# Node tiles of a graph layer worked off inside its edge loop, and an unread matmul per group left out

**Profile.** How to read it: one execution, slowest core, us unless ns; L and a number is a source line. 1 busy time by engine, 2 the same in 40 slices (tenths; PEclk the granted TensorE clock), 3 DMA queues, 4 the chain that set the end, 5 groups by cost and what they waited for, 6 DMA issues and landing times.

```text
span 2701.4 us, 78594 instructions
## 1 busy us (share of the span) xinstructions
PE 2574.2 (95%) x24792; PEld 1893.4 (70%) x24792; DVE 1576.8 (58%) x4257; ACT 979.5 (36%) x2202; POOL 2051.9 (76%) x1856
## 2 busy tenths in 40 slices
PE   8889999999999999989999999999999999999996
PEld 4344444444444445869999999999999999999982
DVE  3745445444544555536666666666666666666664
ACT  2222222222222222334444444444444444444442
POOL 3777777777777774648888888888888888888884
PEclk5989999999999999989999999999999999999998
DMA  6344443444344442568888888888888888888877
GB/s 189 85 131 111 108 108 104 107 108 107 104 108 108 107 105 67 193 160 143 142 143 143 144 143 143 143 143 143 143 144 142 143 144 143 143 144 143 143 121 191
DMA packets 389986, 356.90 MB, mean 132 GB/s; under 512 B 60576, under 2 KB 340672, under 8 KB 389600
## 3 DMA queue, kind: packets, MB, share of 16 engines
q0 software_dynamic: 150528, 141.40, 35.8%
q1 hardware_dynamic: 234784, 208.90, 27.9%
q10 hardware_dynamic: 4544, 4.93, 0.6%
HBM read 244.78 MB, written 135.90 MB: 141 GB/s over the span
## 4 chain that ended last, share of the span: by engine, by line
PE 61%; POOL 19%; issue 12%; DMA 4%; DVE 2%; ACT 0%; DVEq 0%; SPq 0%; ACTq 0%; POOLq 0%
POOL gat L563 18%; PE ps_o L1000 13%; PE ps_w L988 13%; PE ps_d L1009 10%; PE ps_o L998 9%; PE ps_x L1022 6%; PE ps_x L962 3%; DMA gat<-f,gidx 3%; PE ps_n L839 1%; PE ps_idle L102 1%; PE ps_n L838 1%; PE ps_r L922 1%; DVE feats L1221 1%; PE ps_p L102 1%; DMA tab<-summed,sidx 0%
## 5 line engine op out<-in xcount | busy, mean ns | idle before, releaser
L610 POOL DMA_INDIRECT tab<-summed,sidx x784 | 1219.7, 1556 | 266.6 <-issue 212.4
L563 POOL DMA_INDIRECT gat<-f,gidx x784 | 748.2, 954 | 281.6 <-issue 227.6
L1377 DVE TENSOR_TENSOR prod<-ps_w,xg 128x768 f32<-128x768 f32 x392 | 375.3, 958 | 246.5 <-PE ps_w L988 212.7
L1000 PE MATMUL ps_o<-ro_v,prod 128*128 128x96 f32 x3136 | 479.5, 276 | 0.0
L1000 PEld LDWEIGHTS ps_o<-ro_v,prod 128*128 128x128 f32 x3136 | 414.1, 192 | 0.0
L1216 DVE TENSOR_TENSOR feats<-ps_w,gat 128x512 f32<-128x512 f32 x196 | 135.5, 691 | 421.0 <-DMA gat<-f,gidx 370.1
L988 PE MATMUL ps_w<-hid,wf 64*128 64x128 f32 x4704 | 369.7, 290 | 2.0 <-ACT hid L763 2.0
L762 ACT ACTIVATE xg<-ps_x 128x768 f32<-128x768 f32 x392 | 296.3, 808 | 203.3 <-PE ps_x L1022 197.6
L988 PEld LDWEIGHTS ps_w<-hid,wf 64*128 64x128 f32 x4704 | 294.4, 188 | 70.3 <-issue 44.8
L1009 PE MATMUL ps_d<-msg,same 128*128 128x193 f32 x1568 | 332.6, 334 | 0.7 <-ACT summed L781 0.7
L998 PE MATMUL ps_o<-ro_s,prod 96*128 96x96 f32 x1568 | 330.7, 293 | 0.6 <-DVE msg L1388 0.6
(11 more groups left out here) (208 smaller groups left out, 3042.9 us busy)
## 6 DMA issues: line engine op xcount, KB each, us to landing
src_bc<-in_src_rows SPq DMA_DIRECT2D x196, 256.0 KB
tabw<-feat SPq DMA_DIRECT2D x784, 36.0 KB
ea<-in_ea SPq DMA_DIRECT2D x196, 128.0 KB
feat<-fst SPq DMA_DIRECT2D x25, 576.0 KB, 3.4
hot_dst<-in_dst_rows SPq DMA_DIRECT2D x98, 128.0 KB
gat<-f,gidx POOLq DMA_INDIRECT x784
hot_dir<-sh_rows SPq DMA_DIRECT2D x98, 128.0 KB
dst_bc<-hot_dst SPq DMA_DIRECT2D x196, 64.0 KB
```

Of the source, the lines that this page charges most:

```text
L563: pool.indirect_dma_start(out=gat[:, r % 4, k, :], out_offset=None, in_=t["f0"], in_offset=bass.IndirectOffsetOnAxis(ap=gidx[:, r // 4, at ...
L610: pool.indirect_dma_start(out=t["tabs"][into[k]], out_offset=bass.IndirectOffsetOnAxis(ap=sidx[:, r, k:k + 1], axis=0), in_=summed[:, r, k ...
L1000: last = pe.matmul(ps_o[:, k, 96 + 64 * c:192 + 64 * c], prod[:, ur % 2, k, 1 + c, :], ro_v[:, c, :], start=True, stop=True)
L1377: dve.tensor_tensor(prod[:, r % 2, :, :, :].rearrange("p k c e -> p k (c e)"), ps_w4[:, :, 0:3 * P], xg[:, r // 2, r % 2 * 2:r % 2 * 2 + 2 ...
```

**Old kernel.**

| what | value |
|---|---|
| median of 3 runs | 2699.2 us (2699.08 to 2705.44) |
| profiled execution, its own time | 2703.27 us |
| its span | 2701.4 us |
| PE busy | 2574.2 us (95%) |
| GpSimd busy | 2051.9 us (76%) |
| DVE busy | 1576.8 us (58%) |
| ACT busy | 979.5 us (36%) |
| mean granted clock of TensorE | 0.967 |

**Reference program.**

```python
f = [xs @ Wl1_0, xv @ Wl1_1] * a            # layer 0, per node
w = gelu(gelu(ea8 @ Wfc1) @ Wfc2) @ Wfc3    # per edge
mid = products of w, f[src], edge_attr_4    # per edge
ns = segment_sum(mid, dst)                  # dst sorted: neighbouring nodes
x  = layernorm(x + sc + alpha * (ns @ Wl2)) # alpha = ns @ Wa, per node
skip, s, v = x @ W_skip, x @ W_nl0, x @ W_nl1          # layer 1, per node
tp = products of relu(ea64 @ W_fc1) @ W_fc2, (s, v)[dst], unit(edge_attr_3)
out = segment_sum(tp, src) @ W_out + skip   # src not sorted
x  = layernorm(x + [silu(out_s), gate * out_v])
```

**Modification.**

- In the steps of the first layer's loop, node tile u is updated and its layer norm worked out when step 8(u+1)+5 comes, for the tiles 0 to 22; its transpose, projection, staging and store follow in the next seven steps. Tiles 23 and 24 come after the loop.
- A test of the edges decides on the device, as before, whether the fast path holds; it now also asks that the node tiles be final in those steps.
- The layer norm's root is worked out on DVE from an integer guess and three Newton steps, in place of ACT's Sqrt; staging goes from GpSimd to ACT, straight from PSUM; `fst` has one buffer in place of three.
- The unit edge directions, weights and scalings of the second layer are prepared in early steps of the same loop. One join is left.
- The skip rows stay in SBUF and are added at the end by two matmuls per chunk with the identity, in place of a start value of the first table.
- `idle_matmuls(pe, ps_p, ident, 1)`, whose output nobody reads, is taken out of each step. `ps_h1` and `ps_h2` share a PSUM bank, so that the first matmul of a step waits on `g2_done` in place of `g1_done`.

```diff
+def turn_step(u):
+    return 8 * (u + 1) + 5
+def groups_before(u):
+    return min(8 * (u + 1) + 2, NGRP)
+def tile_at(s, lag, tiles=LOOPED):          # LOOPED = range(0, 23)
+    u, rest = divmod(s - lag - 5, 8)
+    return u - 1 if rest == 0 and u - 1 in tiles else None
...
 # PE, first layer
                 def layer1(u, r, j):
                     pe.wait_ge(ea8_in[r], 16 * (j + 1))
-                    since(pe, g1_done, u)
+                    since(pe, g2_done, u)
...
                             since(pe, part_done, u)
-                            idle_matmuls(pe, ps_p[:, :], ident[:, :], 1)
                             pe.wait_ge(sel_ready, u + 1)
                             pe.wait_ge(prod_done, u + 1)
                             tile_sums(pe, ur, part_ready)
...
+                        v = tile_at(s, 0)
+                        if v is not None:
+                            update(v, ps_nd, groups_before(v))
+                        v = tile_at(s, 3)
+                        if v is not None:
+                            turn(v, ps_nd, tr_done)
+                        v = tile_at(s, 4)
+                        if v is not None:
+                            project(v, ps_nd, xt2_done, y_ready)
                     split_steps(pe, NGRP, 3, step, head=NGRP)
+                    for v in range(LOOPED[-1] + 1, NT):
+                        update(v, node_bank(v), groups_before(v))
+                    for v in range(LOOPED[-1] + 1, NT):
+                        turn(v, node_bank(v), tr_done)
+                        project(v, node_bank(v), xt2_done, y_ready)
...
-                    join(1, ps_h1w, 3)
-                    nodes()
                     pe.wait_ge(w_in4, 16 * (8 + 2 * len(WF2_PARTS)))
+                    join(ps_p, 4)
                     hidden(0, 0, 0)
-                    join(2, ps_idle, 6)
...
 # DVE, first layer
+                def updated(u, bank):
+                    here = xres[:, u, :]
+                    vec = here[:, S:D].rearrange("p (u c) -> p u c", c=3)
+                    dve.wait_ge(r_ready, u + 1)
+                    link(dve.tensor_tensor(alpha, bank[:, S:S + 1], a2_col[:, u:u + 1], ALU.mult))
+                    link(dve.scalar_tensor_tensor(here[:, 0:S], bank[:, 0:S], alpha, here[:, 0:S], ALU.mult, ALU.add))
+                    link(dve.scalar_tensor_tensor(vec, bank[:, 65:161].rearrange("p (c u) -> p u c", c=3), alpha, vec,
+                                                  ALU.mult, ALU.add))
+                    link(dve.bn_stats(bst, here))
+                    link(dve.bn_aggr(mv[:, u, :], bst))
+                    link(dve.tensor_scalar(ntmp[:, 1, u:u + 1], mv[:, u, 1:2], EPS, None, ALU.add))
+                def normalised(u):
+                    var, inv = ntmp[:, 1, u:u + 1], rstd[:, u:u + 1]
+                    link(dve.tensor_scalar(seed[:, 0:1], var.bitcast(I32), 1, None, ALU.logical_shift_right))
+                    link(dve.tensor_scalar(seed[:, 1:2], seed[:, 0:1], -1.0, float(MAGIC), ALU.mult, ALU.add))
+                    guess = seed[:, 1:2].bitcast(F32)
+                    for _ in range(3):
+                        link(dve.scalar_tensor_tensor(half, guess, var, guess, ALU.mult, ALU.mult))
+                        link(dve.tensor_scalar(half, half, -0.5, 1.5, ALU.mult, ALU.add))
+                        link(dve.tensor_tensor(inv, guess, half, ALU.mult))
+                        guess = inv
+                    dve.tensor_scalar(xres[:, u, :], xres[:, u, :], mv[:, u, 0:1], inv, ALU.subtract, ALU.mult).then_inc(x1_done, 1)
...
+                        v = tile_at(s, 0)
+                        if v is not None:
+                            updated(v, ps_nd)
+                        v = tile_at(s, 1)
+                        if v is not None:
+                            normalised(v)
...
 # ACT, first layer
+                    v = tile_at(u, 3)
+                    if v is not None:
+                        turned(v, ps_nd)
+                    v = tile_at(u, 4)
+                    if v is not None:
+                        skipped(v, ps_nd)
+                        rows_out(v, ps_nd)
+                    v = tile_at(u, 5)
+                    if v is not None:
+                        crosses(v, ps_nd)
...
 # DMA queue of SyncE, first layer
+                    v = tile_at(u, 7)
+                    if v is not None:
+                        store_feat(v)
...
 # PE, end stage
-                    for n, part in enumerate((tsum[:, m % 2, :, :], tabs[:, m % RING5, 2, :, :], tabs[:, m % RING5, 3, :, :])):
+                    for n, part in enumerate((skip[:, m * FT:(m + 1) * FT, :], tsum[:, m % 2, :, :],
+                                              tabs[m % RING5][:, 2, :, :], tabs[m % RING5][:, 3, :, :])):
```

More of the change, by code:

```diff
@@ L57 @@
 LOADS_AT = 15
+SH_FROM, SH_ROOT, RO_AT, W4_AT, RO_SCALE = 20, 25, 14, 34, 60
+LOOPED = range(0, 23)
+MAGIC = 0x5F3759DF
 CHUNK = (0, 32, 160)
@@ L142, in gnn_kernel @@
         f1 = sb(top, "f1", [P, NT, D])
+        skip = sb(top, "skip", [P, NT, OW])
         xres = sb(top, "xres", [P, NT, D])
@@ L195, in gnn_kernel @@
             w_v2 = sb(c1, "w_v2", [96, 2, 96])
[L196 to L200, removed]
+            frow = skip[:, :, :].rearrange("p a f -> p (a f)")[:, 0:NT * D].rearrange("p (m a f) -> p m a f", m=NC, a=FT)
+            thr = sb(c1, "thr", [P, NT - 1])
             ps_n = [pb(c1p, f"ps_n{i}", [P, 512]) for i in range(6)]
@@ L250, in gnn_kernel @@
             gidx_done = sem(cs, "gidx_done")
+            xt = sb(c2, "xt", [P, 2, NP + 64])
+            xt_s, xt_v = xt[0:S, 0, 0:NP], xt[0:96, 1, 0:NP]
+            flat = xt[:, :, :].rearrange("p a b -> p (a b)")
+            dirs = flat[0:RP, 0:RT * 3 * P].rearrange("p (a c e) -> p a c e", a=RT, c=3)
+            dsq, dinv, dtmp = (flat[0:RP, (3 + k) * RT * P:(4 + k) * RT * P].rearrange("p (a e) -> p a e", a=RT) for k in range(3))
+            nsq, ntm, nin = (flat[:, k * TILES:(k + 1) * TILES] for k in range(3))
@@ L276, in gnn_kernel @@
[L276 to L279, removed]
+            attr_in, sq_done, root_done = sem(cs, "attr_in"), sem(cs, "sq_done"), sem(cs, "root_done")
+            wn_in2 = sem(cs, "wn_in2")
+            r_ready, x1_done, tr_done, xt2_done, y_ready, y_done = (
+                sem(cs, n) for n in ("r_ready", "x1_done", "tr_done", "xt2_done", "y_ready", "y_done"))
@@ L319, in gnn_kernel @@
             goht_done, gx_ready, gstep, gfeat_done = (sem(cs, n) for n in ("goht_done", "gx_ready", "gstep", "gfeat_done"))
-            tabs = sb(c4, "tabs", [P, RING5, NTAB, FT, OW])
+            tabs_w = sb(c4, "tabs", [P, RING5 - 1, NTAB, FT, OW])
+            f1_flat = f1[:, :, :].rearrange("p a f -> p (a f)")
+            tabs = [tabs_w[:, i, :, :, :] for i in range(RING5 - 1)]
+            tabs += [f1_flat[:, 0:NTAB * FT * OW].rearrange("p (k a f) -> p k a f", k=NTAB, a=FT)]
             tsum = sb(c4, "tsum", [P, 2, FT, OW])
@@ L417, in load @@
                         load_ea8(u + 1, (r + 1) % 2)
-                load_ea8(0, 0)
[L419 to L426, removed]
+                    if u in (W4_AT, W4_AT + 1):
+                        load_fc1(u - W4_AT)
+                    if W4_AT + 2 <= u < W4_AT + 2 + len(WF2_PARTS):
+                        load_fc2(u - W4_AT - 2)
+                    if W4_AT + 12 <= u < W4_AT + 15:
+                        load_out(u - W4_AT - 12)
+                    v = tile_at(u, 7)
+                    if v is not None:
+                        store_feat(v)
+                load_ea8(0, 0)
+                sp.wait_ge(rz, 3)
                 sp.dma_start(r_raw[0:S, 0, 0:S], t["L0_gnn_Wl2_s"][0:S, :]).then_inc(r_in, 16)
@@ L443, in _ @@
[L443 to L477, removed]
+                sp.wait_ge(consts, 1)
+                for a in range(RT):
+                    sp.dma_start(sh_rows[:, a, 0, :], ones[0:RP, :]).then_inc(sh_out, 16)
+                sp.wait_ge(z_ok, 1)
+                split_steps(sp, NGRP, 0, load, 2, head=NGRP)
+                sp.wait_ge(hot_out, 16 * NGRP)
@@ L479, in first_rows @@
+                sp.wait_ge(root_done, 2)
+                load_hot(0, 0)
+                load_hot(1, 1)
+                load_edges(0, 0)
+                load_src(0, 0)
+                for u in range(NT):
+                    if u not in LOOPED or turn_step(u) + 7 >= NGRP:
+                        store_feat(u)
+                sp.wait_ge(tab_out, 16 * NTAB * (NGRP // 2))
+                sp.wait_ge(feat_out, 16 * NT)
                 def first_rows(g):
@@ L667, in _, with scale_updates @@
                 act.activation(w3[:, :], w3raw[:, :], ACT.Copy, scale=1.0 / 8.0).then_inc(w3_ok, 1)
+                def scale_updates():
+                    act.wait_ge(r_in, 16 * 8)
+                    inv = 3072.0 ** -0.5
+                    act.activation(r_s[0:S, 0, :], r_raw[0:S, 0, 0:65], ACT.Copy, scale=inv).then_inc(r_ok, 1)
```

(138 more changed lines are left out.)

387 lines of the change are left out of this document (138 added, 249 removed).

**After the run.** Run time went down by 2.2%.

| | before | after |
|---|---|---|
| median of the runs | 2698.63 us (8 runs) | 2637.76 us (8 runs, 2629.17 to 2646.33) |
| profiled execution, its own time | 2703.27 us | 2641.34 us |
| span of that execution | 2701.4 us | 2639.4 us |

Ratio after to before 0.9778 [0.9759, 0.9796]: 2.2% faster, some 60 us.

A forecast was written before the change was run, and what follows sets the result against it. The prediction took GpSimd's gathers, 5.0 us per group, to bound the first layer. From 2698.63 us before, 110 - 23 = 87 us saved between the layers, less about 4 us given back, led to 2616 us, range 2598 to 2650.

The forecast's parts named there:

- The gathers set the first layer's pace, so the unread matmul frees no time: First layer: GpSimd's four gathers take 5.0 us per group; removing the matmul frees about 1.2 us of PE, no time.
- The tiles fit into the loop: First layer's loop: 23 of 25 tiles fit; each adds 3.6 us DVE, about 3 ACT, 2 PE per 40 us.
- 110 us less 23 us for two tiles behind the loop, 87 saved: Between the layers: the node stage's 110 us shrinks to 23 us serial for the two tiles left, saving 87 us.
- I give back about 4 us: Loss of about 4 us: ten matmuls add skip rows at the end, and stores share DMA engines with gathers.
- the clock stays at 1.2 GHz and PE binds, 2960 us: First layer: without the filler PE takes 6.8 us per group, 350 us more, about 2960 us; slower given 0.06.
- a slowed PE is a busy one: First layer: reason to doubt that the clock stays low; neighbouring stretches are back at 1.00.

**Why the prediction was right, with one term too small.**

The cause of the outcome is the place of the node tiles. Before, 25 tiles were worked off alone between the layers: 125.5 us from the last gather to the second layer's first window matmul. After, 23 tiles are worked off inside the first layer's loop, whose pace the gathers set, and the stretch is 37.3 us long. With ten of the tiles put back behind the loop, and nothing else changed but the banks that they use, the stretch was 86.2 us, 48.9 more, and the kernel took 0.9967 of the time before, in place of 0.9778. (Another 15.0 us of that run lie in the second layer, which took longer in every changed kernel on its chip.)

- **"The gathers set the first layer's pace, so the unread matmul frees no time": right.** With only that matmul taken out of the kernel before, the time was 1.0003 [0.9984, 1.0021] of it; with only that matmul put back into the kernel after, the gathers of the first layer took 1004.7 us from first to last instead of 1003.4.
- **"The tiles fit into the loop": right.** DVE had 3.7 us more work a tile (3.6 predicted), ACT 1.9 (3 predicted), PE 2.3 us by the kernel with the unread matmul put back (2 predicted). With ten tiles fewer in the loop the gathers took 1 us less.
- **"110 us less 23 us for two tiles behind the loop, 87 saved": right.** From the last-but-one tile's update at 1072.6 us to the first window matmul at 1095.1 there are 22.5 us; the whole stretch shrank by 88.2 us. Of the pieces, the update took 1.6 us (2 predicted), the two tiles' DVE work 8.5 us (8), transpose to projection 3.1 us (2), ACT's staging 1.3 us (3), the store 2.8 us (4), and from there to the first window matmul 5.2 us (4). That the sum is so close is in part luck: pieces too long and too short made up for each other.
- **"I give back about 4 us": the term that was too small.** It priced skip matmuls and DMA engines shared with the stores only. Measured were about 26 us, 22 more, and the time came out 22 us above the 2616 predicted: 12.7 us more between first and last gather, 6.5 us in the second layer, 4.6 us at the end, and 2.4 us at the start that vary from run to run whatever the kernel.
- **What the first term of those was: work that the diff moves along with the tiles.** The normalising of the second layer's edge directions left the stage between the layers and became 16.8 us of DVE work in the loop, beside 3.7 us per tile. In its old place it was hidden: the chain that ended last runs through that stage by PE's matmuls and GpSimd's staging and holds no piece of DVE. With the normalising cut to one column and three loads also moved to later steps, the gathers took 993.9 us from first to last; with the loads moved alone, 1000.9. So some 7 of the 12.7 us are the normalising; 2.5 may be the loads, which lies within the 4 us by which single profiles differ; 3.2 remain for the tiles and all else. About half of the 7 us is gathers that took longer while they were issued beside it (2.95 us at most, 0.946 at the median); the rest is idle time before the gathers, which need a buffer that DVE frees; their ring of buffers holds only four groups.
- **The end: argued, not shown.** Adding the skip rows in the end stage takes PE 8.9 us there, in 20 matmul records of 566 ns, and the end is longer by 4.6 us; it was also longer (71.6 to 75.7 us against 67.3 and 68.4) in the five other kernels with the change. It wasn't taken out by itself.
- **The second layer: open.** Each of its 784 scatters takes 1563 ns at the median instead of 1552, which makes 8.6 us in all. With the scatter's sums and row numbers at their old addresses it was 1563 ns too. No prediction term stood for it. It does not account for the whole either, since the loss differs by run at the same median: the layer is 6.5 us longer here, 6.7 and 9.9 us in two kernels with the change that ran together on one chip, and 18.5 to 21.5 us in three on another, where the kernel before without its unread matmul kept 1465.9 us.
- **The rival, "the clock stays at 1.2 GHz and PE binds, 2960 us": came in part, and cost nothing.** Without the unread matmul alone, the granted clock fell from 0.96 to 0.76 over the first layer's steady 600 us, in turns at the lower and the upper level. At the lower level PE took 6.0 us a group (6.8 predicted), more than the gathers' 5.0, so there it did fall behind. But it did not stay there: PE was busy for all of the 20 us from 490 to 510 us at 0.50, then the clock rose to 1.00, and at 3.4 us a group PE caught up, as the prediction had argued ("a slowed PE is a busy one"). The gathers' ring of four groups carried the difference, and they took 990.8 us as before (990.7). The Trainium skill ("TensorE: Matmul & The Clock Gate", Part 1) has the gate pass one of two rates according to how busy PE has been; the trace agrees as to the direction: PE was busy for 2.17 us in the five in which the clock fell (485 to 490 us), and all the time before it rose.

The skip matmuls' group in the end stage after, in the columns that groups always have:

```profile
L1112 PE MATMUL ps_x<-skip,ident 128*128 128x480 f32 x20 | 8.9, 566 | 0.0
```

**What to carry to other kernels.**

A stage that stands alone between two loops can be worth nearly its whole length when the loop before it is paced by one engine and its work belongs to others: here 88 us of 125.5. Read the pace from the one busy row that does not move, and the room from the others. Then go through the diff once more for work that travels with it and was hidden where it lay: here 23 tiles, with some 85 us of short DVE instructions, cost about 3 us, no more than single profiles differ by, and one block of 16.8 us of long ones cost 7. A filler matmul that keeps PE's clock up is only worth something where PE binds; check that by the pace of the loop and not by PE's busy share, which a slower clock itself raises (here 535 of 600 us, at 0.76, with a quarter of PE's work gone).

**What the runs showed of the hardware.**

- **A long vector instruction with two inputs stretched the gather issued beside it; one with a single input did not.** A gather takes GpSimd 0.946 us at the median; beside a 2.95 us and a 2.60 us DVE instruction with two inputs it took 3.35 and 2.86, beside a reciprocal of 5.04 us 0.95. The timeline after:

```profile
138.50 2.95 DVE L1235 TENSOR_TENSOR xt<-xt 112x2688 f32<-112x2688 f32 x1
138.92 3.35 POOL L596 DMA_INDIRECT gat<-f,gidx  x1 [0.30 <-issue]
...
220.04 5.04 DVE L1252 RECIPROCAL xt<-xt 128x784 f32<-128x784 f32 x1
...
221.37 0.95 POOL L596 DMA_INDIRECT gat<-f,gidx  x1 [0.31 <-issue]
...
236.81 2.60 DVE L1263 TENSOR_TENSOR sh<-sh,xt 128x2352 f32<-128x2352 f32 x1
237.36 2.86 POOL L596 DMA_INDIRECT gat<-f,gidx  x1 [0.30 <-issue]
```

  Both long gathers end 0.8 us after the vector instruction does, some 2 us late. With the second instruction and the ten around it cut to one column, no gather after 140 us took more than 1.25 us. The Trainium skill ("GPSIMD Engine Reference", 1. Specifications) states that GpSimd's SBUF interfaces are shared with VectorE and contended by DVE instructions with two SBUF inputs; this trace agrees, with 3.35 and 2.86 us in place of 0.946, and shows the size for the issue of an indirect DMA.
- **A load came late behind a store in the same DMA queue.** PE waited 15.41 us for its edge features, until 152.82 us, and 15.51 us in the kernel before. In that step SyncE's queue holds a store of DVE's results ahead of the load: the results were done at 141.45 us, the store went out at 141.48, the load at 147.96. That the load waited for the store is read from the program and these times and was not tested by itself.
- **The scatter's cost moved by 11 ns (1552 to 1563) with a change that leaves its instruction alone**: 1563 or 1564 ns in all kernels that hold the change, and also with its source at the old address. Over 784 scatters that is 8.6 us, a third of a per cent of this kernel; it stays unexplained.
